# The guard under the sums of squares moved from VectorE to GpSimd, in front of the power that it guards

## The chip, the cores and the metric

The kernel runs on the 8 cores of one Trainium2 chip, one sequence of the batch on each, with no exchange between the cores. A core has five engines that work side by side: TensorE (PE, with its weight loads as PEld), VectorE (DVE), ScalarE (ACT), GpSimd (POOL) and SyncE (SP). Each runs its own list of instructions in order, and semaphores tie the lists together. The metric is the device time of the slowest core in microseconds. The kernel before takes 189.01 us, the median of 3 runs (188.89 to 189.67).

## The reference

The input is 8 sequences of 512 tokens with 128 features. Four residual blocks follow each other, each on a layer norm of x: a long convolution (order 2), a block of two transformer layers with local attention, a single-head attention, and a mixture of 8 experts with the top 2 chosen. The change touches the second block alone. What it computes there, per layer:

```python
h = shift_token(x)
q, k, v = split(h @ wqkv)                       # 8 heads of 64
l2norm = lambda t: t / clip(norm(t), 1e-12)     # over the 64 of a head
q, k = l2norm(q) * q_scale, l2norm(k) * k_scale
q, k = rotary_xpos(q, k)
x = x + local_attention(q, k, v) @ wo           # windows of 64, one window back
x = x + gated_gelu_mlp(layernorm(shift_token(x)))
```

The norm is never taken as such. For each token and head the kernel forms the sum of squares s, then max(s, 1e-24), and raises that to the power -0.5. The product with k is made on the keys; the one with q is applied later, as the scale of the exponential and in its offset. The max is the guard that this change moves: it stands for the clip at 1e-12.

## The kernel before

A core holds its sequence as 4 tiles of 128 tokens (t = 0 to 3) and walks both layers (l = 0, 1) tile by tile. Work is cut into stages, and the order of the stages on each of the four compute engines is a list written out by hand (`PROGRAM`): an engine's n-th `ssq`, say, is the n-th key of that stage's list of keys. There is no scheduler, so an engine does exactly what its list says, and waits where an input is late. A key is (l, t, n), with n = 1 for the keys of the attention and n = 0 for the queries; `KEYS_OF` puts n = 1 first.

One tile and one n goes through these stages:

- `qkv` (PE) makes the projection in a PSUM bank; `sq` (ACT, L862) squares it into the tile `sq`.
- `ssq` (DVE, L1132) sums the squares over the 64 of each of 8 heads into `ss[.., 0, ..]`, and then L1134 puts max(s, 1e-24) into `ss[.., 1, ..]`. L1134 waits for L1132 by the semaphore `ss`.
- `rope` (DVE, four operations of L1000) rotates q or k out of the same PSUM bank.
- `rn` (POOL, L1385) waits for `ss` and raises to the power -0.5 into `ss[.., 2, ..]`: one instruction on 128x8 elements, whose end is signalled by `rnorm`.
- `kr` (POOL, L1391) multiplies the rotated keys by that; it waits for `rnorm` and for the end of the rope.
- `qkt` (PE, L625) transposes, `sim` (PE, L632 and L647) forms the scores, `mx` (DVE) takes their maximum (L1168) and multiplies it by the queries' power (`nm`, an L1000 operation on 128x4 elements, waits for `rnorm`); `ex` (ACT, L899) makes the exponentials, `pt`, `av`, `nrm`, `ot`, `wo` (L657, L671, L1179, L679, L686) finish the attention, and `sh`, `fl`, `w1`, `w2` are the layer norm and the MLP.

GpSimd does other things in between, in the order of its own list: the low parts of the weights that are split in two (`split`, L1349, a subtraction of 128x512 elements, 9 of them after 35 us counting the smaller ones), powers of the layer norms (L1354, L1379: 128x2 elements), and a copy of 128x64 (L1375). The names in the rows of the trace are those of the tiles: L1000 is the line of a helper that records every tensor_tensor of VectorE, so its instructions are told apart by their tiles. `pack_filters` and `pack_dft` are buffers that were loaded for the first block and are used again for `t1` and `t2` of the rope.

Of the kernel before, what the change touches and what calls it, by code (L numbers as in the profile page):

```python
# [200 lines left out]
def banks_in(engine):  # L201
# [23 lines left out]
        "hT_lo": ("xT", 1), "hn_lo": ("fT", 1), "zT_lo": ("zT", 1), "ln_step": ("lnA", 3), "y_ready": ("lnB", 1),  # L225
        "bf_step": ("bf", 2), "bf_sb": ("bf", 2), "sd_diffs": ("sd", 1), "cv_m1": ("cvB", 1), "cv_m2": ("cvB", 1),
        "cvI_step": ("cvI", 2), "cv_in": ("cvI", 1), "cvC_step": ("cvC", 4), "cv_out": ("cvC", 1), "x1": ("xadd", 1),
        "rot": ("rope", 2), "ss": ("ssq", 2), "roped": ("rope", 1), "max": ("mx", 1), "nmax": ("mx", 1),
        "rden": ("nrm", 1), "o_sb": ("nrm", 1), "wo_y": ("wo", 1), "sh_step": ("sh", 3),
        "fl_sb": ("fl", 1), "glu": ("w1", 1), "ffn_y": ("w2", 1), "x2": ("add2", 1),  # L230
        "l1v_sb": ("l1p", 1), "sc_step": ("sc", 2 * TP), "nmax1": ("sc", 1), "den1": ("av1", 1), "rden1": ("av1", 2),
# [1 line left out]
        "scores": ("gate", 1),  # L233
        "gb_x": ("gb", 1), "ex_x": ("exB", 1),
    },
    "gpsimd": {"w_lo": ("split", 1), "ln_rs": ("lnA", 1), "rnorm": ("rn", 1), "kr": ("kr", 1), "edge": ("sh", 1), "y_b2": ("fl", 1),
               "ff_rs": ("sh", 1)},
}
EVENTS = {e: of for by in SIGNALS.values() for e, of in by.items()}
# [74 lines left out]
def build(nc, packs, x_dram, pack_dram, out):  # L314
# [4 lines left out]
    with ctx:  # L319
# [72 lines left out]
        fl = sb("fl", [P, T, D])  # L392
# [588 lines left out]
        def _(dve):  # L981
# [20 lines left out]
            for stage, key in program_of("vector"):  # L1002
# [120 lines left out]
                elif stage == "ssq":  # L1123
# [6 lines left out]
                        dve.wait_ge(sem["rnorm"], n_of("rnorm", (*earlier, n)))  # L1130
                    dve.wait_ge(sem["sq_sb"], n_of("sq_sb", key))
                    v.reduce_sum(ss[:, g4, 0, of_heads], sq[:, of_heads, :], AX).then_inc(sem["ss"], 1)  # L1132
                    dve.wait_ge(sem["ss"], n_of("ss", key, 1))
                    v.tensor_scalar(ss[:, g4, 1, of_heads], ss[:, g4, 0, of_heads], 1e-24, None, ALU.max).then_inc(sem["ss"], 1)  # L1134
                elif stage == "rope":

                    l, t, n = key
# [190 lines left out]
        def _(pool):  # L1328
# [14 lines left out]
            for stage, key in program_of("gpsimd"):  # L1343
                if stage == "split":

                    name, n = key
                    at = slice(n * SPLIT_PIECE, min((n + 1) * SPLIT_PIECE, SPLIT_COLS[name]))
                    pool.wait_ge(sem["w_hi"], n_of("w_hi", key))
                    g_.tensor_tensor(split[name][1][:, at], flat(w[name])[:, at], split[name][0][:, at].bitcast(f32),  # L1349
                                     ALU.subtract).then_inc(sem["w_lo"], 1)  # L1350
                elif stage == "lnA":
                    j, p = key
                    pool.wait_ge(sem["ln_step"], n_of("ln_step", key))
                    g_.tensor_tensor(rs[:, of_pair(p), 1], rs[:, of_pair(p), 0], neg_half[:, 0:TP],  # L1354
                                     ALU.pow).then_inc(sem["ln_rs"], 1)
                elif stage == "rope0":
                    rope_tables(0)
                elif stage == "fl" and key == (0, 0):
                    pool.wait_ge(loaded["ffn0"], LOADED)
                    pool.wait_ge(sem["fl_sb"], n_of("fl_sb", key))  # L1360
                    g_.tensor_tensor(y[:, of_pair(0), :], y[:, of_pair(0), :],
                                     w["b20"].unsqueeze(1).to_broadcast([P, TP, D]), ALU.add).then_inc(sem["y_b2"], 1)
                    rope_tables(1)
                elif stage == "fl":
                    l, p = key
                    pool.wait_ge(loaded[f"ffn{l}"], LOADED)
                    pool.wait_ge(sem["fl_sb"], n_of("fl_sb", key))
                    g_.tensor_tensor(y[:, of_pair(p), :], y[:, of_pair(p), :],
                                     w[f"b2{l}"].unsqueeze(1).to_broadcast([P, TP, D]), ALU.add).then_inc(sem["y_b2"], 1)
                elif stage == "sh":  # L1370
                    l, p = key
                    if p < PAIRS - 1:

                        pool.wait_ge(sem["wo_y"], n_of("wo_y", (l, TP * p + TP - 1)))
                        g_.tensor_copy(edge[:, l, :], y[:, TP * p + TP - 1, D // 2:]).then_inc(sem["edge"], 1)  # L1375
                    else:
                        pool.sem_inc(sem["edge"], 1)
                    pool.wait_ge(sem["sh_step"], n_of("sh_step", key))
                    g_.tensor_tensor(rs[:, of_pair(p), 1], rs[:, of_pair(p), 0], neg_half[:, 0:TP],  # L1379
                                     ALU.pow).then_inc(sem["ff_rs"], 1)  # L1380
                elif stage == "rn":
                    l, t, n = key
                    g4, of_heads = ring("sim", (l, t), 4), slice(n * HEADS, (n + 1) * HEADS)
                    pool.wait_ge(sem["ss"], n_of("ss", key))
                    g_.tensor_tensor(ss[:, g4, 2, of_heads], ss[:, g4, 1, of_heads], neg_half[:, 0:HEADS],  # L1385
                                     ALU.pow).then_inc(sem["rnorm"], 1)
                elif stage == "kr":
                    g4 = ring("sim", key, 4)
                    pool.wait_ge(sem["rnorm"], n_of("rnorm", (*key, 1)))
                    pool.wait_ge(sem["roped"], n_of("roped", (*key, 1)))  # L1390
                    g_.tensor_tensor(t1[g4][:, 1, :, :], t1[g4][:, 1, :, :],  # L1391
                                     ss[:, g4, 2, HEADS:].unsqueeze(2).to_broadcast([P, HEADS, DH]), ALU.mult).then_inc(sem["kr"], 1)
# [20 lines left out]
```

## Time and profile before

| | us |
|---|---|
| median of 3 runs (lowest, highest) | 189.01 (188.89, 189.67) |
| the profiled execution | 190.32 |
| its span on the slowest core | 187.9 |
| spans of the 8 cores | 185.5 to 187.9 |
| PE busy, DVE busy | 165.0 (88%), 139.0 (74%) |
| ACT busy, POOL busy | 107.5 (57%), 67.5 (36%) |
| chain that ended last: PE, DVE | 43%, 41% |
| chain that ended last: ACT, POOL | 3%, 2% |
| 16 powers of L1385 | 26.1 |
| 16 sums of L1132 | 10.9 |

The profile is of one execution; 2.4 us of its time lie outside the span. The busy shares are averages over stages that differ. The attention of the two layers lies at about 37 to 76 us and at 88 to 123 us, and there the slices of both VectorE and PE in the page read mostly 8 or 9 tenths. Lines are those of the kernel before throughout this part.

### The profile page before, as it was taken

How to read it: one execution, taken by the hardware profiler on the slowest of the kernel's cores; microseconds unless marked ns; L12 is line 12 of the kernel's file. 1: busy time of each engine (PE TensorE's matmuls, PEld its weight loads, DVE VectorE, ACT ScalarE, POOL GpSimd, SP SyncE). 2: the span in 40 equal slices, each digit the busy share in tenths (PEclk: the TensorE clock that was granted, in tenths of full speed). 3: DMA queues.
4: the chain of work that ended last, by engine and by line, in shares of the span. 5: the costliest groups of instructions: out<-in, count | busy, mean ns of one | idle time of the engine just before them, and what ended most of it. 6: DMA issues, size and time to landing. Idle time of an engine off the chain costs nothing.

```text
span 187.5 us, 4271 instructions; the slowest of 8 cores (185.5 to 187.9 us)
## 1 busy us (share of the span) xinstructions
PE 165.0 (88%) x1524; PEld 142.0 (76%) x1524; DVE 139.0 (74%) x456; ACT 107.5 (57%) x243; POOL 67.5 (36%) x66
## 2 busy tenths in 40 slices
PE   6799865998889797698999988797999699999995
PEld 6697764877657585696886857676988599799995
DVE  2734657589999988467999999967567955978363
ACT  2132640295499594873587949499337836845450
POOL 0200991149774808801735658332012110010000
PEclk9999997599999999999999999999999999999999
DMA  5999997022200100000010130100000000000100
GB/s 115 254 315 306 320 339 273 0 57 62 55 2 3 28 3 2 0 3 0 16 46 0 34 85 3 30 0 3 0 3 0 0 0 5 0 0 0 33 0 28
DMA packets 3814, 11.38 MB, mean 61 GB/s; under 512 B 465, under 2 KB 1746, under 8 KB 3410
## 3 DMA queue, kind: packets, MB, share of 16 engines
q1 hardware_dynamic: 3376, 10.79, 19.8%
q10 hardware_dynamic: 418, 0.33, 0.6%
q8 instruction: 12, 0.20, 0.4%
q14 instruction: 8, 0.07, 0.1%
HBM read 8.99 MB, written 0.26 MB: 49 GB/s over the span
## 4 chain that ended last, share of the span: by engine, by line
PE 43%; DVE 41%; issue 7%; ACT 3%; POOL 2%; DMA 2%; DVEq 0%; ACTq 0%; POOLq 0%
PE ps L791 8%; DVE ps L1000 7%; DVE t L1000 6%; DVE ss L1132 5%; DVE peak L1168 4%; PE ps L497 3%; PE ps L686 3%; DVE pack_dft L1000 3%; PE ps L494 3%; PE ps L495 3%; PE ps L723 2%; DVE arena L1000 2%; DMA x<-in_x 2%; PE ps L517 2%; DVE pack_filters L1000 2%
## 5 line engine op out<-in xcount | busy, mean ns | idle before, releaser
L1385 POOL TENSOR_TENSOR ss<-ss,neg_half 128x8 f32<-128x8 f32 x16 | 26.1, 1639 | 20.4 <-DVE ss L1134 20.3
L517 PE MATMUL ps<-still 128*128 128x256 f32 x136 | 23.7, 324 | 1.5 <-DVE qT L993 1.5
L899 ACT ACTIVATE spectra<-ps,nm,ss 128x128 f32<-128x128 f32 x64 | 23.4, 476 | 2.2 <-DVE nm L1000 2.2
L517 PEld LDWEIGHTS ps<-still 128*128 128x128 f32 x136 | 20.7, 222 | 2.1 <-DVE qT L993 1.5
L1354 POOL TENSOR_TENSOR rs<-rs,neg_half 128x2 f32<-128x2 f32 x8 | 5.7, 715 | 37.2 <-DVE rs L1000 37.1
L977 ACT ACTIVATE pack_experts<-ps,pack_experts 128x256 f32<-128x256 f32 x32 | 12.7, 475 | 9.8 <-PE ps L497 8.2
L791 PE MATMUL ps<-pack_experts 128*128 128x128 f32 x128 | 16.0, 277 | 0.0
L791 PEld LDWEIGHTS ps<-pack_experts 128*128 128x128 f32 x128 | 15.0, 192 | 0.1
L1132 DVE TENSOR_REDUCE ss<-sq 128x8 f32<-128x512 f32 x16 | 10.9, 680 | 1.8 <-ACT sq L862 1.7
L862 ACT ACTIVATE sq<-ps 128x512 f32<-128x512 f32 x16 | 9.7, 613 | 4.3 <-PE ps L490 4.2
L657 PE MATMUL ps<-pack_permute,spectra 128*128 128x128 f32 x64 | 9.9, 279 | 2.3 <-ACT spectra L899 2.2
L1323 DVE SCALAR_TENSOR_TENSOR x<-ps,lg,x 128x128 f32<-128x128 f32 x32 | 9.7, 345 | 2.3 <-PE ps L791 2.1
L487 PE MATMUL ps<-wqkv_hi,hT_hi 128*128 128x512 f32 x24 | 10.9, 452 | 0.4 <-ACT hT_hi L849 0.4
L1168 DVE TENSOR_REDUCE peak<-ps 128x4 f32<-128x512 f32 x16 | 10.9, 684 | 0.0
L490 PE MATMUL ps<-wqkv_hi,hT_lo 128*128 128x512 f32 x24 | 10.2, 427 | 0.5 <-DVE hT_lo L1000 0.4
L812 ACT ACT_TABLE_LOAD x7 | 9.0, 1283 | 2.5 <-issue 2.4
L657 PEld LDWEIGHTS ps<-pack_permute,spectra 128*128 128x128 f32 x64 | 7.1, 141 | 4.2 <-ACT spectra L899 3.9
L909 ACT COPY pT<-ps 128x512 f32<-128x512 f32 x16 | 9.5, 624 | 0.9 <-PE ps L657 0.9
L880 ACT COPY arena<-ps 128x512 f32<-128x512 f32 x8 | 4.8, 600 | 9.0 <-PE ps L625 9.0
L488 PE MATMUL ps<-wqkv_lo,hT_hi 128*128 128x512 f32 x24 | 9.9, 413 | 0.0
L671 PE MATMUL ps<-vskew,pT 128*64 128x65 f32 x128 | 9.1, 224 | 0.8 <-issue 0.7
L671 PEld LDWEIGHTS ps<-vskew,pT 128*64 128x64 f32 x128 | 8.1, 137 | 2.3 <-issue 2.1
(213 smaller groups left out, 466.5 us busy)
## 6 DMA issues: line engine op xcount, KB each, us to landing
pack_experts<-in_experts SPq DMA_DIRECT2D x1, 2120.0 KB, 27.0
vskew<-arena SPq DMA_DIRECT2D x14, 130.0 KB, 2.3
pack_attn<-in_attn SPq DMA_DIRECT2D x1, 1280.0 KB, 15.4
pack_ffn<-in_ffn SPq DMA_DIRECT2D x2, 601.0 KB, 19.2
pack_attn<-in_attn SPq DMA_DIRECT2D x1, 1152.0 KB, 19.9
pack_filters<-in_filters SPq DMA_DIRECT2D x1, 768.0 KB, 8.1
pack_dft<-in_dft SPq DMA_DIRECT2D x1, 704.0 KB, 10.1
pack_rope<-in_rope SPq DMA_DIRECT2D x1, 640.0 KB, 11.5
```

The costliest lines, as they stand in the source:

```text
L487: mm(o, acts[0], weights[0], start=True, stop=False)
L490: return mm(o, acts[1], weights[0], start=False, stop=True)
L517: last = mm(o[:, 0:CP], still[:, 0:P], still[:, 0:CP], start=True, stop=True)
L657: last = tr(o[:, j * P:(j + 1) * P], src[:, par, j, :], ident)
L671: last = mm(o[q, j * (DH + 1):(j + 1) * (DH + 1)], weights[:, par, j, q], values[:, t, 2 * j + par, :], start=True, stop=True)
L791: last = mm(o[:, n * D:(n + 1) * D], eh[ring("exA", key, 4)][:, c, n * P:(n + 1) * P], w["e_w2"][:, e, c, :], start=c == 0, stop=c == EH / ...
L899: last = activation(pr[g][:, par, j, :], o[:, j * FRAME:(j + 1) * FRAME], ACT.Exp, bias=nm[:, g, par, j:j + 1], scale=ss[:, ring("sim", (l ...
L977: activation(eh[ring("exA", key, 4)][:, c, :], bank(stage, key, "h")[:, c * CP:(c + 1) * CP], ACT.Relu, bias=w["e_b1"][:, e, c:c + 1]).the ...
L1000: return v.tensor_tensor(o, i0, i1, op)
L1132: v.reduce_sum(ss[:, g4, 0, of_heads], sq[:, of_heads, :], AX).then_inc(sem["ss"], 1)
L1168: v.tensor_reduce(peak[:, g, par, :], bank("sim", (l, t), par).rearrange("p (j k) -> p j k", k=FRAME), AX, ALU.max, negate=True).then_inc( ...
L1385: g_.tensor_tensor(ss[:, g4, 2, of_heads], ss[:, g4, 1, of_heads], neg_half[:, 0:HEADS], ALU.pow).then_inc(sem["rnorm"], 1)
```

## The change

The guard of L1134 is no longer done by VectorE. GpSimd does the same operation on the same elements, right in front of the power, and between the two it waits on a new semaphore, `ss_least`. VectorE's `ssq` is now one instruction with one increment of `ss`. No list in `PROGRAM` is altered. All tiles, sizes and the other engines' instructions are as they were.

```diff
@@ SIGNALS
-        "rot": ("rope", 2), "ss": ("ssq", 2), "roped": ("rope", 1), "max": ("mx", 1), "nmax": ("mx", 1),
+        "rot": ("rope", 2), "ss": ("ssq", 1), "roped": ("rope", 1), "max": ("mx", 1), "nmax": ("mx", 1),
-    "gpsimd": {"w_lo": ("split", 1), "ln_rs": ("lnA", 1), "rnorm": ("rn", 1), ...
+    "gpsimd": {"w_lo": ("split", 1), "ln_rs": ("lnA", 1), "ss_least": ("rn", 1), "rnorm": ("rn", 1), ...
@@ vector, stage ssq
                     v.reduce_sum(ss[:, g4, 0, of_heads], sq[:, of_heads, :], AX).then_inc(sem["ss"], 1)
-                    dve.wait_ge(sem["ss"], n_of("ss", key, 1))
-                    v.tensor_scalar(ss[:, g4, 1, of_heads], ss[:, g4, 0, of_heads], 1e-24, None, ALU.max).then_inc(sem["ss"], 1)
@@ gpsimd, stage rn
                     pool.wait_ge(sem["ss"], n_of("ss", key))
+                    g_.tensor_scalar(ss[:, g4, 1, of_heads], ss[:, g4, 0, of_heads], 1e-24, None, ALU.max).then_inc(
+                        sem["ss_least"], 1)
+                    pool.wait_ge(sem["ss_least"], n_of("ss_least", key))
                     g_.tensor_tensor(ss[:, g4, 2, of_heads], ss[:, g4, 1, of_heads], neg_half[:, 0:HEADS],
                                      ALU.pow).then_inc(sem["rnorm"], 1)
```

VectorE's list around the sums for tiles 1 and 2 of layer 0, before. A row is a line of the kernel, the operation, what it writes and reads, the size, and the semaphores that it waits for (`t` is the rope's result, `peak` the maxima of the scores).

```order
L1000 TENSOR_TENSOR ps<-ps,rope_c 128x512 [waits rot]
L1000 TENSOR_TENSOR t<-ps,t 128x512 [waits rot]
L1132 TENSOR_REDUCE ss<-sq 128x8 [waits sq_sb]
L1134 TENSOR_SCALAR ss<-ss 128x8 [waits ss]
L1168 TENSOR_REDUCE peak<-ps 128x4 [waits sim_ps]
L1000 TENSOR_TENSOR nm<-peak,ss 128x4 [waits rnorm,max]
```

The same place after the change:

```order
L1000 TENSOR_TENSOR ps<-ps,rope_c 128x512 [waits rot]
L1000 TENSOR_TENSOR t<-ps,t 128x512 [waits rot]
L1132 TENSOR_REDUCE ss<-sq 128x8 [waits sq_sb]
L1166 TENSOR_REDUCE peak<-ps 128x4 [waits sim_ps]
L1000 TENSOR_TENSOR nm<-peak,ss 128x4 [waits rnorm,max]
```

The guard is gone between the sum and the maximum, at all 16 places, and the operation behind it does not wait for the sum. GpSimd's list from the power of the keys of tile 0 to those of the queries of tile 0 and the keys of tile 1 in layer 0, before (`pack_filters` and `t` are the rotated keys, `wqkv_lo` a part of the split weights):

```order
L1385 TENSOR_TENSOR ss<-ss,neg_half 128x8 [waits ss]
L1391 TENSOR_TENSOR pack_filters<-pack_filters,ss 128x512 [waits roped,rnorm]
L1349 TENSOR_TENSOR wqkv_lo<-pack_attn,wqkv_hi 128x512 [waits w_hi]
L1385 TENSOR_TENSOR ss<-ss,neg_half 128x8 [waits ss] x2
L1391 TENSOR_TENSOR t<-t,ss 128x512 [waits roped,rnorm]
```

And after:

```order
L1383 TENSOR_SCALAR ss<-ss 128x8 [waits ss]
L1386 TENSOR_TENSOR ss<-ss,neg_half 128x8 [waits ss_least]
L1392 TENSOR_TENSOR pack_filters<-pack_filters,ss 128x512 [waits roped,rnorm]
L1347 TENSOR_TENSOR wqkv_lo<-pack_attn,wqkv_hi 128x512 [waits w_hi]
L1383 TENSOR_SCALAR ss<-ss 128x8 [waits ss]
L1386 TENSOR_TENSOR ss<-ss,neg_half 128x8 [waits ss_least]
L1383 TENSOR_SCALAR ss<-ss 128x8 [waits ss]
L1386 TENSOR_TENSOR ss<-ss,neg_half 128x8 [waits ss_least]
L1392 TENSOR_TENSOR t<-t,ss 128x512 [waits roped,rnorm]
```

Each power has a guard in front of it and waits for it; what follows on GpSimd stands in the same order. The lists of PE, ACT and SP are the same.

## Rows read from the trace of the kernel before

**Rows 1.** Spans of the cores: core, us from first to last instruction, mean TensorE clock.

```profile
core 0: 185.6 us, clock 1.000
core 1: 187.9 us, clock 0.982
```

**Rows 2.** Busy us of the engines in two stretches, of 38.50 and 35.00 us.

```profile
37.50:76.00 38.50, 33.14 (x378) 25.89 (x376) 35.46 (x88) 27.50 (x63) 25.26 (x21) 0.99 0.11 26
...
88.00:123.00 35.00, 31.76 (x349) 25.35 (x348) 33.63 (x81) 24.76 (x55) 19.72 (x16) 1.00 0.12 29
```

**Rows 3.** Line L1134: duration ns min/median/max, first and last start.

```profile
L1134 DVE TENSOR_SCALAR ss<-ss x16: 171/171/173, 38.2 to 122.0; 128x8 f32<-128x8 f32 x16
```

**Rows 4.** VectorE in order of time around one guard: start us, us, what.

```profile
49.26 0.69 DVE L1000 TENSOR_TENSOR t<-ps,t 128x512 f32<-128x512 f32 x1
49.87 0.67 DVE L1132 TENSOR_REDUCE ss<-sq 128x8 f32<-128x512 f32 x1
50.58 0.17 DVE L1134 TENSOR_SCALAR ss<-ss 128x8 f32<-128x8 f32 x1
50.66 0.68 DVE L1168 TENSOR_REDUCE peak<-ps 128x4 f32<-128x512 f32 x1
```

**Rows 5.** Chain that ended last, at its guards: start us, us, what.

```profile
39.49 0.04 DVE ss L1134
...
71.92 0.18 DVE ss L1134
...
72.17 1.65 POOL ss L1385
...
115.01 0.04 DVE ss L1134
```

**Rows 6.** GpSimd in order of time, layer 0.

```profile
0.74 0.10 POOL L1330 MEMSET neg_half<- 128x8 f32 x1 [0.29 <-POOLq L1401]
...
50.83 1.64 POOL L1385 TENSOR_TENSOR ss<-ss,neg_half 128x8 f32<-128x8 f32 x1 [0.57 <-DVE ss L1134]
...
56.20 1.04 POOL L1391 TENSOR_TENSOR t<-t,ss 128x512 f32<-128x512 f32 x1 [0.28 <-DVE t L1000]
...
71.37 0.69 POOL L1379 TENSOR_TENSOR rs<-rs,neg_half 128x2 f32<-128x2 f32 x1 [1.66 <-DVE rs L1000]
72.17 1.64 POOL L1385 TENSOR_TENSOR ss<-ss,neg_half 128x8 f32<-128x8 f32 x1
73.78 2.50 POOL L1349 TENSOR_TENSOR e_w_lo<-pack_experts,e_w_hi 128x512 fp32r<-128x512 f32 x2
```

**Rows 7.** Line L1375, GpSimd's copy: duration ns min/median/max.

```profile
L1375 POOL COPY edge<-y x2: 236/236/236, 69.5 to 125.1; 128x64 f32<-128x64 f32 x2
```

**Rows 8.** VectorE in order of time, at three products nm and one start of fl.

```profile
51.38 0.16 DVE L1000 TENSOR_TENSOR nm<-peak,ss 128x4 f32<-128x4 f32 x1
...
56.69 0.57 DVE L1000 TENSOR_TENSOR nm<-peak,ss 128x4 f32<-128x4 f32 x1
...
72.10 0.32 DVE L1206 TENSOR_SCALAR fl<-y,mv,rs 128x64 f32<-128x64 f32 x1
...
74.28 0.79 DVE L1000 TENSOR_TENSOR nm<-peak,ss 128x4 f32<-128x4 f32 x1 [0.53 <-POOL ss L1385]
```

**Rows 9.** GpSimd in order of time, layer 1, up to the last tile's keys.

```profile
113.37 1.64 POOL L1385 TENSOR_TENSOR ss<-ss,neg_half 128x8 f32<-128x8 f32 x1 [2.20 <-DVE ss L1134]
115.26 1.64 POOL L1385 TENSOR_TENSOR ss<-ss,neg_half 128x8 f32<-128x8 f32 x1 [0.25 <-DVE ss L1134]
116.86 1.28 POOL L1349 TENSOR_TENSOR e_w_lo<-pack_experts,e_w_hi 128x512 fp32r<-128x512 f32 x1
118.10 1.04 POOL L1391 TENSOR_TENSOR t<-t,ss 128x512 f32<-128x512 f32 x1
```

**Rows 10.** TensorE in order of time, behind those keys.

```profile
119.19 1.09 PE L625 MATMUL ps<-pack_permute,t 128*128 128x128 f32 x8 [0.86 <-POOL t L1391]
120.58 0.66 PE L679 MATMUL ps<-pack_permute,t 128*128 128x128 f32 x4 [0.29 <-DVE t L1000]
```

More of the change, by code:

```diff
@@ L235 @@
     },
-    "gpsimd": {"w_lo": ("split", 1), "ln_rs": ("lnA", 1), "rnorm": ("rn", 1), "kr": ("kr", 1), "edge": ("sh", 1), "y_b2": ("fl", 1),
+    "gpsimd": {"w_lo": ("split", 1), "ln_rs": ("lnA", 1), "ss_least": ("rn", 1), "rnorm": ("rn", 1), "kr": ("kr", 1), "edge": ("sh", 1), "y_b2": ("fl", 1),
                "ff_rs": ("sh", 1)},
```

## The prediction

> **What bounds the kernel now.** I read the spans first, then the busy times by stretch, the chain of waits, and each engine in order of time around the guard. The slowest core is core 1 with a span of 187.9 us; its profiled execution took 190.32 us, so 2.4 us lie around the span. Core 0 has 185.6 us, at a mean clock of 1.000 against 0.982 [rows 1]. That difference lies ahead of 38 us, in the page's row of the clock, and the change is behind it.
>
> The guards run from 38.2 to 122.0 us [rows 3], that is in the attention of the two layers. There VectorE is busy for 35.46 of 38.50 us and 33.63 of 35.00 us, 92% and 96%. TensorE has 33.14 and 31.76, and some of that is filler; GpSimd has 25.26 and 19.72, so it has room on average [rows 2]. The chain agrees: through both stretches it runs mostly along VectorE, and it holds 14 of the 16 guards, the first at 39.49 and the last at 115.01 [rows 5]. The two that it leaves out are the one at 38.2, behind which VectorE waits for ScalarE's next square, and the last, at 122.0. So an instruction less on VectorE should shorten the time, as long as the engines that feed it keep up. From 123 us on the chain goes over the other engines, and I take what has been won by then as kept.
>
> **What one guard costs VectorE.** The guard lasts 171 ns, all 16 alike [rows 3]. What it costs is told by starts. With it the sum starts at 49.87, the guard at 50.58 and the maximum at 50.66: 0.79 us from the sum to the maximum. Without it the maximum waits for nothing of the sum, and then it should follow as the sum itself follows the rope's last operation: 49.87 - 49.26 = 0.61 us behind an operation of 0.69 [rows 4]. The sum is about as long, 0.67. So a guard costs 0.79 - 0.61 = 0.18 us. From below it is 0.08, the distance from the guard's start to the next (if the maximum were still held until the sum has ended); from above 0.20, its 0.17 with the wait in front. I take 0.18, since the rows show this very pair of neighbours.
>
> The Trainium skill's page "VectorE: DVE Perf Modes", section "The DRAIN you can't avoid", first says that the next operation does not start before the pipe is empty, whatever the semaphores, and then that one which is not held starts earlier. Here it does start earlier, 0.08 before the end that the row gives [rows 4]. By the first rule the sum would go by 0.08 to 0.1 a guard and come out near 0.8 us.
>
> **What it costs GpSimd.** Call d the time from the start of the new guard to the start of the power. No tensor_scalar of GpSimd and no wait for its own semaphore is in this trace. Neighbours: a fill of 128x8 lasts 0.10 [rows 6], a copy of 128x64 0.236 [rows 7], a power of 128x2 0.69 [rows 6], a product of 128x512 1.04 [rows 9]. I take 0.15 for the guard, between the first two, since 8 elements of a simple operation are nearer to these than to a power. For the hand-over I take 0.10: from VectorE's guard, which ends at 50.75, to the power at 50.83 it is 0.08 across engines [rows 4, 6]. So d is 0.25, with 0.10 (a fill, no gap) and 1.04 + 0.10 as the ends. Before, the sum's end was followed by 0.03 of wait, 0.17 of guard and 0.08 of hand-over, 0.28 in all; now by 0.08 + d = 0.33. Where GpSimd is idle, a power therefore starts only 0.05 later against its sum, and the sums come earlier. Where it is not idle, each guard adds all of d.
>
> **Layer 0, 38 to 76 us.** Six guards of the chain lie ahead of 70 us: 6 x 0.18 = 1.08 us. I took VectorE's inputs one by one (squares, scores, results of the attention) and found each there more than 1 us earlier, or driven by VectorE itself, but for two places:
> - At 56.69 the product nm lasts 0.57 instead of 0.16, and ends as GpSimd's product on the keys (56.20 + 1.04 = 57.24) does [rows 6, 8]. That one starts after GpSimd's previous work, which comes some 0.6 earlier, and nm would be ready 0.72 earlier: 0.12 lost.
> - At 71.92 nothing is won. VectorE's fl starts at 72.10 only because GpSimd's power of the layer norm runs from 71.37 to 72.06 [rows 6, 8]. Worse, the power of the last queries, which nm at 74.28 waits for, started at 72.17, just as GpSimd came free. Now the guard goes in between: about 72.10 + 0.25 = 72.35, 0.18 later against the rest.
>
> Left are 1.08 - 0.12 - 0.18 = 0.78 us. The two subtractions at 73.78 then hold nm up as before (its 0.79 us end with the first of them), only shifted [rows 6, 8].
>
> **Layer 1, 88 to 123 us.** Seven guards: 7 x 0.18 = 1.26 us. The place that gives some back is the last keys. GpSimd does two powers, a subtraction and the product, at 113.37, 115.26, 116.86 and 118.10, the last three without a pause [rows 9], and TensorE has waited 0.86 us for the product when it starts at 119.19 [rows 10]. After the change the first power starts at 113.37 - 5 x 0.18 + 0.05 = 112.52, ends at 114.16, the next guard and power run to 114.16 + 0.25 + 1.64 = 116.05, the subtraction and the product to 118.29: 0.85 earlier than the 119.14 of before. TensorE's transposes then end 0.85 earlier, at 119.43, and the step behind them, which waited for VectorE at 120.58 [rows 10], starts there: 1.15 earlier, and not 1.26. So 1.26 - 0.11 = 1.15 us are left.
>
> **The sum.** 0.78 + 1.15 = 1.93 us. At four places in layer 1 (the MLP's last product, the residual sum, the low part of the next tokens, the scores of tile 0) VectorE has only 0.2 to 0.4 us until it meets its inputs, and part of what it wins is used up there; I take 0.2 off and round to 1.7. The profiled execution of 190.32 would be 188.6, and the median of 189.01 becomes 187.3.
>
> **The rivals.**
> - *The gain is mostly absorbed.* TensorE has 5.4 and 3.2 us of idle time in the two stretches [rows 2], and its path and ScalarE's exponentials lie close beside VectorE's. For it speaks that they are almost as busy; against it that their waits there end with VectorE's results. If one half of the 14 places leads nowhere, with 0.12 + 0.18 + 0.11 lost as above, 1.26 - 0.41 = 0.85 us remain, at worst some 0.3: 188.2 to 188.7.
> - *GpSimd becomes the bound, slower.* The price is d, the place are the runs of GpSimd without a pause: at 72 us, and from 113 to 119. In layer 0 the sum is 1.08 - 0.12 - (d - 0.07), in layer 1 the product on the keys comes 0.85 - 2 x (d - 0.25) earlier, of which the step at 120.58 sees 0.30 more. That is 1.03 - d and 1.65 - 2 x d; together they reach zero at d of about 0.9. At the upper end, d = 1.14, they give -0.11 and -0.63, and every other pair of powers behind each other (44.3, 60.3, 101.0 us) loses as well, for which I put 0.5: 1.2 us slower, 190.2. Only the product of 64 times the elements speaks for such a d, and the fill and the copy against it.
> - *The first guard pays once for its code.* A first call that costs more than the later ones would show in a first copy longer than the second; both last 236 ns [rows 7]. The price that matters is the slack of the first keys, about 3 us by the order in time of GpSimd and TensorE: a one-time cost of X gives 187.3 + (X - 3), and slower than before from X = 4.7 on. The Trainium skill's "GPSIMD Engine Reference", section "Instruction dispatch", has about 6 us for the first call of a freshly loaded function; by that figure this would be 190.3, an estimate.
> - *The guard locks VectorE out of SBUF.* GpSimd's products and subtractions do hold nm up [rows 6, 8]; if the guard did so, each time for at most d, the operation hit would have to be one with both inputs in SBUF. Right behind the sum none stands: they are the rope, the maxima or the reciprocals, which read PSUM. And nm at 51.38 lasts its usual 0.16 in the middle of a power that runs from 50.83 to 52.47 [rows 6, 8]. What it would cost is within the first rival's 188.2. The Trainium skill's "SBUF — State Buffer" has the pair of ports that the two share locked for the whole instruction. The trace agrees for products and subtractions, not for the power; by the rule, all nm that meet one of the new guards would wait too.
>
> **How the numbers follow.** The forecast, 1.2 to 2.6 us faster (186.4 to 187.8): 0.64. Absorbed: 0.25, of which two fifths still come out over 0.5% faster. GpSimd as the bound: 0.05. Code paid once: 0.03. Locked out, at no measurable change: 0.03. A measurement of this kernel tells about 0.5%, 0.95 us, from no change: faster is below 188.1, slower above 190.0. So faster 0.64 + 0.10 = 0.74, the same 0.15 + 0.03 + 0.02 = 0.20, slower 0.06. The upper end of d and the absorbed case reach to 188.7, and I take that; the lower end is 14 x 0.20 = 2.8 us less 0.2, 186.4.
>
> **What would show it.** In the profile after: L1134 gone from VectorE and its busy time down by 2.7 us; 0.61 us from a sum's start to the next operation where it was 0.79; 16 new rows of GpSimd of 0.10 to 0.24, and powers of the same 1.64; the power at 72.17 at about the same distance behind the layer norm's plus d; the product on the last keys some 0.85 us earlier; TensorE at the transposes of 119.19 still waiting for it. The prediction is wrong if VectorE's new idle time before the sums, the maxima or the ropes grows by more than 1 us, if a guard of GpSimd with its hand-over takes over 0.5 us, or if the first of them is much longer than the others.

## The result and the profile after

| | median us | lowest, highest | runs |
|---|---|---|---|
| before | 189.69 | 188.88, 191.51 | 18 |
| after | 188.44 | 187.90, 189.31 | 18 |

The ratio is 0.9932, 95% interval 0.991 to 0.9955. So the change makes the kernel about 1.25 us faster (0.7%; the interval is 0.9 to 1.7 us), where 1.7 us were predicted. The time lies in the predicted range, at its upper side: 187.3 was forecast from a median of before of 189.01, and over these 18 runs before has 189.69. Some executions, of any kernel, run a few per cent longer on the cores of one half of the chip: the medians of the experiments below have them in, the ratios and the two columns on the cores leave them out, and of the profiles only that of both shows such an execution. The profiled execution took 188.70 us, 1.6 less than before's 190.32. The rows of the page that answer to the table of before (busy us, share of the span, instructions):

```profile
PE 164.8 (89%) x1524; PEld 142.2 (76%) x1524; DVE 137.5 (74%) x440; ACT 107.1 (58%) x243; POOL 71.8 (39%) x82
...
PE 43%; DVE 30%; POOL 9%; issue 7%; DMA 5%; ACT 3%; SPq 1%; DVEq 0%; POOLq 0%; ACTq 0%
```

VectorE works 1.5 us less than before (2.7 less in its 16 guards, but some of its products now last longer, see below), and GpSimd 4.3 us more. In the chain that ended last VectorE's share fell from 41% to 30%, and GpSimd's rose from 2% to 9%.

The spans of four of after's cores (core, us, mean TensorE clock), to be held against [rows 1]:

```profile
core 0: 186.0 us, clock 0.982
...
core 4: 184.3 us, clock 1.000
core 5: 185.5 us, clock 0.991
core 6: 185.0 us, clock 0.991
```

Cores differ by as much as the change is worth, and they follow the clock. Core 0 of after and core 1 of before have the same one, and the same slice of it is low (0.77 from 25 to 40 us); below they are compared in order of time. The two stretches of [rows 2], after, core 0 (start:end, us, busy us and count of PE, PEld, DVE, ACT and POOL, clock, DMA share, GB/s):

```profile
37.50:76.00 38.50, 32.67 (x378) 25.67 (x377) 35.46 (x83) 28.33 (x66) 28.34 (x31) 1.00 0.11 26
88.00:123.00 35.00, 32.60 (x365) 26.85 (x363) 32.76 (x74) 26.52 (x60) 22.52 (x24) 1.00 0.12 29
```

In layer 1 VectorE is busy for 0.87 us less. In layer 0 its busy time is the same 35.46 although the guards are gone, 1.4 us of work: other work has become longer, or has moved into the stretch.

**The new instruction.** GpSimd's guard, after (line, duration ns min/median/max, first and last start), and behind it GpSimd in order of time at the place of [rows 6]:

```profile
L1383 POOL TENSOR_SCALAR ss<-ss x16: 238/241/243, 37.8 to 119.7; 128x8 f32<-128x8 f32 x16
```

```profile
49.75 0.24 POOL L1383 TENSOR_SCALAR ss<-ss 128x8 f32<-128x8 f32 x1
50.07 1.65 POOL L1386 TENSOR_TENSOR ss<-ss,neg_half 128x8 f32<-128x8 f32 x1
51.78 0.24 POOL L1383 TENSOR_SCALAR ss<-ss 128x8 f32<-128x8 f32 x1
```

The guard lasts 0.24 us and the power starts 0.08 after its end, so d is 0.32. The first of the 16 is as short as the others. VectorE at the same place, which answers to [rows 4]:

```profile
48.82 0.67 DVE L1132 TENSOR_REDUCE ss<-sq 128x8 f32<-128x512 f32 x1
49.41 0.68 DVE L1166 TENSOR_REDUCE peak<-ps 128x4 f32<-128x512 f32 x1
...
50.93 0.16 DVE L1000 TENSOR_TENSOR nm<-peak,ss 128x4 f32<-128x4 f32 x1
51.01 0.68 DVE L1132 TENSOR_REDUCE ss<-sq 128x8 f32<-128x512 f32 x1
51.81 0.69 DVE L1166 TENSOR_REDUCE peak<-ps 128x4 f32<-128x512 f32 x1
```

From the sum to the maximum it is 49.41 - 48.82 = 0.59 us instead of 0.79, so a guard is worth 0.20. But at 51.01 it is again 0.80. The chain of after names the reason (start us, us, what):

```profile
50.73 1.10 PE ps L647 x32
51.83 0.68 DVE peak L1166
```

The maximum at 51.81 starts as TensorE's scores end: this guard is worth nothing.

**Where layer 0's gain goes.** From 14 us on, up to the first sum, the two cores lie 0.48 us apart (37.49 and 37.01). At the second sum it is 0.65 (38.77 and 38.12): in after TensorE is back at its full clock one matmul earlier (the third of the projection's lasts 0.47 us, before 0.63), and that is not the change. From there the distance grows by 0.2 with a guard, five times, to 1.63 at 61.4 us (61.43 before, 59.80 after, the same pair of operations on t). Then it falls twice. The first time is at 64 us, VectorE and GpSimd of after:

```profile
63.57 0.68 DVE L1166 TENSOR_REDUCE peak<-ps 128x4 f32<-128x512 f32 x1
64.29 0.62 DVE L1000 TENSOR_TENSOR nm<-peak,ss 128x4 f32<-128x4 f32 x1
64.83 0.68 DVE L1166 TENSOR_REDUCE peak<-ps 128x4 f32<-128x512 f32 x1
...
63.88 1.02 POOL L1347 TENSOR_TENSOR l_w_lo<-pack_l,l_w_hi 128x392 fp32r<-128x392 f32 x1
```

and of before, core 1:

```profile
65.92 0.17 DVE L1000 TENSOR_TENSOR nm<-peak,ss 128x4 f32<-128x4 f32 x1
66.00 0.69 DVE L1168 TENSOR_REDUCE peak<-ps 128x4 f32<-128x512 f32 x1
...
64.78 1.02 POOL L1349 TENSOR_TENSOR l_w_lo<-pack_l,l_w_hi 128x392 fp32r<-128x392 f32 x1
```

Before, nm came 0.12 us after the subtraction l_w_lo had ended (64.78 + 1.02 = 65.80). After, VectorE is 1.63 us earlier and GpSimd only 0.90, so nm starts in the middle of the subtraction and ends with it, at 64.91. That is 0.46 us (1.63 to 1.17). The second time is at 72 us, after, VectorE, then GpSimd, then TensorE:

```profile
72.96 1.16 DVE L1000 TENSOR_TENSOR nm<-peak,ss 128x4 f32<-128x4 f32 x1 [0.40 <-POOL ss L1386]
74.04 0.68 DVE L1166 TENSOR_REDUCE peak<-ps 128x4 f32<-128x512 f32 x1
74.76 0.58 DVE L1000 TENSOR_TENSOR nm<-peak,ss 128x4 f32<-128x4 f32 x1
75.26 0.41 DVE L1000 TENSOR_TENSOR hn_lo<-ps,hn_hi 128x256 fp32r<-128x256 f32 x1
...
70.19 0.70 POOL L1377 TENSOR_TENSOR rs<-rs,neg_half 128x2 f32<-128x2 f32 x1 [1.66 <-DVE rs L1000]
70.86 0.24 POOL L1383 TENSOR_SCALAR ss<-ss 128x8 f32<-128x8 f32 x1
71.19 1.67 POOL L1386 TENSOR_TENSOR ss<-ss,neg_half 128x8 f32<-128x8 f32 x1
72.82 2.50 POOL L1347 TENSOR_TENSOR e_w_lo<-pack_experts,e_w_hi 128x512 fp32r<-128x512 f32 x2
...
75.73 0.39 PE L497 MATMUL ps<-hn_lo,w_hi 128*128 128x256 f32 x1 [1.76 <-DVE hn_lo L1000]
```

The power waits behind the new guard, and the two subtractions e_w_lo hold both nm until they end, the first for 1.16 us and the second for 0.58. From 1.19 the distance falls to 0.96. TensorE, which needs hn_lo, waits 1.76 us; before it was 1.52. Layer 0 has given 0.95 - 0.65 = 0.30 us.

**Layer 1.** Here all eight guards pay about 0.2 each (0.13 to 0.23): 0.95 grows to 2.54 at 122 us. Then the last queries and keys give back 0.35. GpSimd, TensorE and VectorE of after, which answer to [rows 9, 10]:

```profile
115.18 1.28 POOL L1347 TENSOR_TENSOR e_w_lo<-pack_experts,e_w_hi 128x512 fp32r<-128x512 f32 x1
116.42 1.04 POOL L1392 TENSOR_TENSOR t<-t,ss 128x512 f32<-128x512 f32 x1
...
117.52 1.09 PE L625 MATMUL ps<-pack_permute,t 128*128 128x128 f32 x8 [1.11 <-POOL t L1392]
118.44 0.60 PE L679 MATMUL ps<-pack_permute,t 128*128 128x128 f32 x4
...
120.67 0.69 DVE L1166 TENSOR_REDUCE peak<-ps 128x4 f32<-128x512 f32 x1 [0.30 <-PE ps L647]
121.77 0.16 DVE L1000 TENSOR_TENSOR nm<-peak,ss 128x4 f32<-128x4 f32 x1 [0.41 <-POOL ss L1386]
```

The product on the keys comes 118.10 - 116.42 = 1.68 earlier on the clock of the trace, 0.73 earlier once the 0.95 are taken off (predicted 0.85). TensorE waits 1.11 for it, the scores come late, and the maximum at 120.67 waits for them. From there to the end the distance stays at 2.19. Layer 1 has given 1.24 us.

**Two cores at the full clock.** The pair above had lost clock ahead of 38 us. VectorE of before, core 0, and of after, core 4, both at 1.000:

```profile
34.48 0.60 DVE L1028 TENSOR_SCALAR y<-x,mv,rs 128x128 f32<-128x128 f32 x2
37.38 0.76 DVE L1000 TENSOR_TENSOR pack_dft<-ps,rope_s 128x256 f32<-128x256 f32 x2
78.20 0.18 DVE L1179 RECIPROCAL rden<-ps 128x4 f32<-128x4 f32 x1 [2.78 <-PE ps L671]
123.49 0.23 DVE L1192 BATCH_NORM_STATS2 st<-y 128x6 f32<-128x64 f32 x1 [0.75 <-PE ps L698]
```

```profile
34.73 0.60 DVE L1028 TENSOR_SCALAR y<-x,mv,rs 128x128 f32<-128x128 f32 x2
37.34 0.76 DVE L1000 TENSOR_TENSOR pack_dft<-ps,rope_s 128x256 f32<-128x256 f32 x2
78.08 0.18 DVE L1177 RECIPROCAL rden<-ps 128x4 f32<-128x4 f32 x1 [2.79 <-PE ps L671]
122.11 0.23 DVE L1190 BATCH_NORM_STATS2 st<-y 128x6 f32<-128x64 f32 x1 [0.75 <-PE ps L698]
```

After starts 0.25 us behind here. The distance goes from -0.25 to 0.04 at the first tile: its second square is ready in time on these cores, while on the pair above the second sum waits for it, and so the tile's two guards pay 0.29 together. It is 0.12 behind layer 0 and 1.38 behind layer 1. So at the full clock layer 0 gives 0.37 us and layer 1 1.26, 1.63 in all.

### The profile page after: what moved, and what is told of

Read it like the earlier page. It is cut to its first block, busy times and chain, and to the rows that moved or that the text cites. A ratio compares the mean times of both kernels' runs of the same rounds, so it can differ in the third digit from the quotient of the medians.

```text
span 186.0 us, 4271 instructions; the slowest of 8 cores (184.0 to 186.0 us)
## 1 busy us (share of the span) xinstructions
PE 164.8 (89%) x1524; PEld 142.2 (76%) x1524; DVE 137.5 (74%) x440; ACT 107.1 (58%) x243; POOL 71.8 (39%) x82
## 4 chain that ended last, share of the span: by engine, by line
PE 43%; DVE 30%; POOL 9%; issue 7%; DMA 5%; ACT 3%; SPq 1%; DVEq 0%; POOLq 0%; ACTq 0%
PE ps L791 8%; DMA pack_dft<-in_dft 5%; DVE ps L1000 5%; POOL ss L1386 4%; DVE peak L1166 4%; DVE t L1000 4%; PE ps L497 4%; PE ps L686 3%; PE ps L494 3%; PE ps L495 3%; DVE pack_dft L1000 3%; PE ps L723 2%; DVE ss L1132 2%; DVE arena L1000 2%; DVE pack_attn L1214 2%
## 5 line engine op out<-in xcount | busy, mean ns | idle before, releaser
L1386 POOL TENSOR_TENSOR ss<-ss,neg_half 128x8 f32<-128x8 f32 x16 | 26.7, 1667 | 1.3
L657 PE MATMUL ps<-pack_permute,spectra 128*128 128x128 f32 x64 | 10.1, 280 | 2.3 <-ACT spectra L899 2.2
L657 PEld LDWEIGHTS ps<-pack_permute,spectra 128*128 128x128 f32 x64 | 7.1, 141 | 4.4 <-ACT spectra L899 4.2
```

Source lines behind the costliest of these rows:

```text
L657: last = tr(o[:, j * P:(j + 1) * P], src[:, par, j, :], ident)
```

## The experiments

Where an edit is shown, the lines with a minus are those of the changed kernel, if not said otherwise. All kernels are timed against before, after as told above, and the others in three groups with medians of before of 189.95 (after_again to twice), 189.69 (only_l0 to held) and 189.62 (the rest). So kernels of different groups are better compared by their ratios than by their medians. Since the clock moves the cores' spans, two columns are added that all compared runs of a kernel give together: the share of its cores that kept TensorE at the full clock through the whole run (a mean clock of 0.999 or 1.000), and the median span of these cores. Over 54 runs of before they are 52% and 185.6 us.

| kernel | median us | ratio to before (95%) | cores at full clock | their span, us |
|---|---|---|---|---|
| after | 188.44 | 0.9932 (0.991, 0.9955) | 38% of 144 | 184.0 |
| after_again | 187.96 | 0.991 (0.9877, 0.9942) | 43% of 88 | 184.0 |
| no_guard | 187.09 | 0.9851 (0.9808, 0.9895) | 44% of 48 | 182.8 |
| both | 191.62 | 1.0085 (1.005, 1.012) | 5% of 88 | 186.5 |
| twice | 191.91 | 1.0119 (1.0066, 1.0172) | 0 of 40 | none |
| only_l0 | 190.10 | 1.0018 (0.9983, 1.0053) | 38% of 96 | 185.3 |
| only_l1 | 188.46 | 0.9931 (0.9908, 0.9955) | 53% of 72 | 184.5 |
| lw_early | 188.79 | 0.9951 (0.9921, 0.9981) | 54% of 80 | 183.5 |
| held | 187.46 | 0.9888 (0.9848, 0.9928) | 48% of 48 | 183.0 |
| filled | 187.42 | 0.988 (0.9845, 0.9914) | 67% of 48 | 184.0 |
| one_kept | 187.93 | 0.9911 (0.988, 0.9943) | 50% of 64 | 183.8 |
| lw_held | 187.02 | 0.9866 (0.9835, 0.9897) | 55% of 40 | 182.5 |
| kept_lw_held | 186.76 | 0.9883 (0.9837, 0.9928) | 50% of 48 | 182.5 |

### The whole change again, and each half of the move alone

**after_again** is the changed kernel once more, in one group with the next three.

> The changed kernel once more, beside the others of this group. Both theories: 0.993 of before, about 1.3 us faster, since nothing differs from the kernel that was measured. In its profile the product nm of tile 2 in layer 0 lasts 0.62 us again, and the second part of the span gives 1.2 us.

1.7 us faster than before by the ratio, 1.1 to 2.3 by its interval, which agrees with the first measurement (the medians are 2.0 apart). Cores at the full clock are 185.6 - 184.0 = 1.6 us faster.

**no_guard** leaves the guard out on both engines, so it drops the lower bound of the sums.

```diff
-                    g_.tensor_scalar(ss[:, g4, 1, ...], ss[:, g4, 0, ...], 1e-24, None, ALU.max).then_inc(sem["ss_least"], 1)
-                    pool.wait_ge(sem["ss_least"], n_of("ss_least", key))
-                    g_.tensor_tensor(ss[:, g4, 2, ...], ss[:, g4, 1, ...], neg_half[...], ALU.pow)
+                    g_.tensor_tensor(ss[:, g4, 2, ...], ss[:, g4, 0, ...], neg_half[...], ALU.pow)
```

> The guard is left out on both engines: GpSimd raises the bare sums to the power -0.5. Theory A (VectorE gives 0.20 us for each of 14 guards, and GpSimd's guard and hand-over of 0.33 us take back part of it at three places): the subtraction l_w_lo ends before nm of tile 2 (0.46 us back), the power at 72 us starts 0.3 us earlier, the last keys 0.6 us earlier; 2.0 to 2.3 us faster than before. Rival B (the guard costs nothing on GpSimd, and the gain that fell short was absorbed by TensorE and ScalarE): the same as the changed kernel, 1.3 us faster than before.

2.8 us faster than before, by the ratio and at the full clock; 2.0 to 2.3 were expected. VectorE's part of the move is worth 2.8 us, and GpSimd's costs 184.0 - 182.8 = 1.2 us of it.

**both** keeps VectorE's guard and adds GpSimd's (against before):

```diff
+                    g_.tensor_scalar(ss[:, g4, 0, ...], ss[:, g4, 1, ...], 1e-24, None, ALU.max).then_inc(sem["ss_least"], 1)
+                    pool.wait_ge(sem["ss_least"], n_of("ss_least", key))
```

> VectorE keeps its guard as before the change, and GpSimd does one more in front of its power, with the wait. Theory A: the cost on GpSimd alone; 0.26 us at 72 us, 0.4 us where the subtraction l_w_lo then meets nm of tile 2, 0.3 us at the last keys of layer 1: 0.8 to 1.1 us slower than before. Rival B: the same as before, within 0.2 us.

At the full clock it is 186.5 - 185.6 = 0.9 us slower than before, as the first theory expected, though that stands on 4 of its 88 cores; its time is 1.6 slower by the ratio (0.85%), more than expected. Of its cores only 5% keep the full clock. That was the first sign that a longer chain on GpSimd does something to TensorE's clock.

**twice** gives GpSimd two guards in a row:

```diff
+                    pool.wait_ge(sem["ss_least"], n_of("ss_least", key, 1))
+                    g_.tensor_scalar(ss[:, g4, 0, ...], ss[:, g4, 1, ...], 1e-24, None, ALU.max).then_inc(sem["ss_least"], 1)
```

> The changed kernel with a second guard and a second wait on GpSimd in front of each power, 0.33 us more each. Theory A: 0.33 us more at 72 us, up to 0.4 us more at nm of tile 2, and 0.66 us more at the last keys, of which TensorE sees 0.5: 0.9 to 1.3 us slower than the changed kernel, so about as long as before. Rival B: as the changed kernel.

The second guard lasts 0.23 us. The time was 3.5 to 4 us over after's, not 0.9 to 1.3: a miss. No core kept the full clock. Of two cores with the same clock (one late drop each), the one of twice loses 1.8 us against the one of after_again by the end of the attention, 1.2 in layer 0 and 0.6 in layer 1 (cores 1 of both, the distance at the start of the program taken off). So 0.32 us more in front of each power costs more than the first 0.32 did (1.2). The rest goes with the clock, as every core of its profile drops behind layer 0 (see below); how much of it the clock takes wasn't measured by itself.

### Layer by layer

**only_l0** and **only_l1** move the guard in one layer and leave it on VectorE in the other (`l == 0` or `l == 1` around GpSimd's two lines, the opposite around VectorE's).

> The guard is moved to GpSimd in layer 0 alone, the 8 guards of layer 1 stay on VectorE. Theory A (the two profiles, read by stretches): 0.3 us faster than before. Rival B (each half of the guards gives half): 0.65 us faster.

> The guard is moved in layer 1 alone. Theory A: 1.2 us faster than before, nearly all of the change's gain. Rival B: 0.65 us faster.

At the full clock layer 0 alone is 0.3 us faster and layer 1 alone 1.1, close to the 0.30 and 1.24 read from the traces; together they make 1.4 of the 1.6. But layer 0's 0.3 us don't show in its time (ratio 1.0018, and 0.3 us is less than its interval can tell): it has fewer cores at the full clock than before, 38% against 52%. only_l1 keeps 53%, and its time equals that of the whole change. So all of this change that shows in the time is layer 1's.

### The two operations that hold nm up

**lw_early** has GpSimd do l_w_lo earlier, in a pause ahead of the two powers and the product that stood before it:

```diff
-        lnA lnA rope0 split ... rn kr split rn rn kr split rn rn split kr split rn
-        rn kr split sh rn split split fl sh ...
+        lnA lnA rope0 split ... rn kr split rn rn kr split rn rn split kr split split rn
+        rn kr sh rn split split fl sh ...
```

> The changed kernel with one unit of GpSimd's list moved: the subtraction l_w_lo stands in the pause of 2.4 us ahead of the powers of tile 2's queries, no longer ahead of nm of tile 2. Theory A (that subtraction holds the pair of SBUF ports while nm waits): nm lasts 0.16 us instead of 0.62, and the time is 0.4 to 0.5 us below the changed kernel's, 1.7 us below before. Rival B (nm was long for another reason, or its delay led nowhere): the same as the changed kernel.

The nm of 64 us, core 0 of lw_early:

```profile
64.33 0.16 DVE L1000 TENSOR_TENSOR nm<-peak,ss 128x4 f32<-128x4 f32 x1
```

0.16 us instead of 0.62. At the full clock the kernel is 184.0 - 183.5 = 0.5 us faster than after, what the first theory expected. Its time doesn't show it: by the ratio it is 0.9 us below before, not 1.7 (the median over the runs of the slowest core's span is 185.8 us, as in after). In its profile TensorE still waits 1.76 us for hn_lo, and two cores lose clock behind it.

**held** lets the two subtractions e_w_lo wait for the second of the nm they blocked:

```diff
+                    if key == ("e_w1", 0):
+                        pool.wait_ge(sem["nmax"], n_of("nmax", (0, 3, 1)))
```

> The changed kernel, with the two subtractions e_w_lo that follow the power at 72 us held back until both products nm of tile 3 in layer 0 are done (a wait for their semaphore). Theory A (the subtractions take the ports just ahead of nm, whose 1.16 and 0.58 us are waits): nm lasts 0.16 us twice, and the exponentials of tile 3 start 0.9 us earlier; 0.8 to 1.2 us faster than the changed kernel. Rival B (TensorE and ScalarE are late there by other chains): the same as the changed kernel. If the late subtractions delay the rope tables of layer 1 or the residual sum with the second bias, it is slower.

VectorE and GpSimd, core 0 of held:

```profile
72.10 0.16 DVE L1000 TENSOR_TENSOR nm<-peak,ss 128x4 f32<-128x4 f32 x1
72.18 0.42 DVE L1000 TENSOR_TENSOR hn_lo<-ps,hn_hi 128x256 fp32r<-128x256 f32 x1
...
72.41 2.52 POOL L1349 TENSOR_TENSOR e_w_lo<-pack_experts,e_w_hi 128x512 fp32r<-128x512 f32 x2 [1.24 <-DVE nm L1000]
```

Both nm last 0.16 us, TensorE's wait for hn_lo is down to 0.38, no core drops behind it, and the time is 2.1 us below before by the ratio. At the full clock it is 1.0 us below after. It was not only the guard's own 0.23 that was lost at 72 us: with the subtractions out of the way, before's own loss there goes as well.

### Is it the pause that costs the clock?

The stretch of 72 to 90 us on two cores of after_again, 0 and 2 (columns as in the stretches above), and then TensorE of core 0 in order of time, with four matmuls L657 ahead of the drop and four in it:

```profile
72.00:90.00 18.00, 15.71 (x128) 13.60 (x127) 11.18 (x36) 11.46 (x24) 6.98 (x9) 0.91 0.01 1
72.00:90.00 18.00, 15.39 (x159) 13.30 (x159) 11.92 (x37) 12.32 (x26) 8.15 (x10) 1.00 0.01 3
```

```profile
74.24 0.39 PE L497 MATMUL ps<-hn_lo,w_hi 128*128 128x256 f32 x1 [1.76 <-DVE hn_lo L1000]
74.82 0.60 PE L657 MATMUL ps<-pack_permute,spectra 128*128 128x128 f32 x4
76.31 1.05 PE L657 MATMUL ps<-pack_permute,spectra 128*128 128x128 f32 x4
```

On core 0 the granted clock falls to the 1.2 GHz level behind the 1.76 us wait, and TensorE's matmuls take up to twice as long until about 79 us. VectorE's next reciprocal then waits 3.95 us for TensorE; on cores that keep 2.4 GHz it is 2.79. So a drop costs 1.16 us. By the pause that TensorE makes for hn_lo, and the number of the 8 cores of a profile whose clock of 72 to 90 us is 0.91:

| kernel | pause, us | cores that drop |
|---|---|---|
| held, filled, lw_held | 0.35 to 0.39 | 0, 0, 0 |
| no_guard | 1.40 | 0 |
| before, only_l1, one_kept | 1.52 | 0, 0, 0 |
| after, after_again, only_l0, lw_early | 1.76 | 2, 4, 4, 2 |
| both | 1.93 | 5 |
| twice | 2.14 | 8 |

These are counts from one profile each, and the pause goes along with the rest of the kernel. With the same 1.76 us, 10 of the 16 cores that had kept the full clock from 25 to 40 us drop, and 2 of the 16 that had not.

The runs without a profile bear on it too. A core that has only the late drop has a mean clock of 0.991 and a span about 1.0 to 1.5 us over those at the full clock (cores 6 and 5 of after). Cores with 0.991 and a span more than 0.9 over are 5% in before, 17%, 18% and 21% in after, after_again and only_l0, 40% in both, and 3% in only_l1. lw_early, with its pause of 1.76 us, has 6% of them and 54% of its cores at the full clock, so the runs bear the pause out in three kernels of the four. Two runs vary it by other means.

**filled** is the changed kernel in which TensorE repeats six times, while it waits, the two matmuls that it has just done (`again` is 6 at the first hn_lo, and 0 after):

```diff
+                for _ in range(again):
+                    mm(o, weights[0], acts[0], start=True, stop=False)
+                    mm(o, weights[1], acts[0], start=False, stop=True)
```

> The changed kernel, but at the first MLP product of layer 0 TensorE repeats its first two matmuls six times (into the same bank, overwritten by the real ones) while it waits for hn_lo at 74 us, so that its pause there is about 0.4 us and not 1.76. Nothing else differs, and GpSimd's chain is as in the changed kernel. Theory C (the guard's 0.24 us on GpSimd lengthens that pause from 1.52 to 1.76 us, behind which 2 to 4 of 8 cores fall to the 1.2 GHz clock for 4 us and lose 1.2 us): no core shows a clock below 1.00 between 72 and 90 us, and the median is 0.3 to 0.8 us below the changed kernel's. Rival D (the drop has another cause, such as the total load of the chip): as many cores drop as in the changed kernel, and the time is the same.

Nothing else moves: nm still lasts 1.16 us, and hn_lo comes as late as in after. TensorE, core 0 of filled, in order of time, and then the stretch:

```profile
74.18 0.39 PE L502 MATMUL ps<-hn_lo,w_hi 128*128 128x256 f32 x1 [0.35 <-DVE hn_lo L1005]
```

```profile
72.00:90.00 18.00, 16.78 (x144) 14.55 (x144) 12.28 (x38) 11.63 (x25) 8.11 (x9) 1.00 0.01 2
```

No core drops there. Over its runs 67% of the cores keep the full clock, against 38% and 43% in after, 4% show the late drop by the measure above, against 17% and 18%, and the span of the cores at the full clock is unchanged at 184.0. This is what a pure effect of the clock looks like, and it shows that the drop hangs on the pause. By the ratios its time is 0.6 to 1.0 us below after's; since the intervals of the ratios overlap, that gain in time is likely and not shown.

The rows show the clock at one of its two levels, 1.2 or 2.4 GHz, and a fall behind a pause in TensorE's work. The Trainium skill's "TensorE: Matmul & The Clock Gate", Part 1, describes it so: the low level is the default and activity releases it. This case agrees, with 1.05 us for what takes 0.60 behind the pause, and none of that where the pause is filled.

**one_kept** leaves one guard on VectorE, that of the last queries of layer 0, where [rows 6] have GpSimd without a pause at 72.17:

```diff
+                    if key == (0, 3, 0):
+                        dve.wait_ge(sem["ss"], n_ss(key, 1))
+                        v.tensor_scalar(ss[:, g4, 1, ...], ss[:, g4, 0, ...], 1e-24, None, ALU.max).then_inc(sem["ss"], 1)
```

> The changed kernel, but the one guard of the queries of tile 3 in layer 0 stays on VectorE, where it lies behind a wait for GpSimd anyway. Theory C: the pause of TensorE is 1.4 to 1.52 us again, no core drops in its clock there, the products nm of tile 3 come 0.25 us earlier; 0.5 to 1.0 us below the changed kernel. Rival D: 0.2 us below it, with as many cores dropping.

At the full clock 183.8, 0.2 below after: the queue at 72 us is worth that much. The pause of TensorE is back at 1.52 us, and no core drops in the profile. By the ratio (0.9911) its time is that of after_again and 0.4 us below after's; that the clock returns part of it fits the profile, and 6% of cores with the late drop over its runs, but the times can't tell.

### Put together

**lw_held** is lw_early and held in one, **kept_lw_held** adds one_kept.

> Both moves on GpSimd together: the subtraction l_w_lo in the earlier pause, and the two e_w_lo held until nm of tile 3 is done. Theories A and C: the 0.46 us at nm of tile 2 and the 1.1 us of the held subtractions add up, since no clock is lost between them; 1.5 us below the changed kernel, 2.6 us below before. Rival B: as the kernel with the held subtractions alone, 2.1 us below before.

> Both moves on GpSimd, and the guard of the queries of tile 3 in layer 0 on VectorE. Theory A: the power at 72 us starts 0.25 us earlier, and with it nm and the exponentials: 0.2 us below the kernel with both moves. Rival B: the same as that.

2.6 and 2.9 us below before by the medians (1.3% and 1.2% by the ratios), and 1.5 below after at the full clock (182.5 for both). They can't be told apart (0.2 us was expected between them), so with the subtractions moved no difference shows from where that one guard is done. These are the fastest of all versions that compute the same thing. no_guard, with no guard at all, has 182.8. What was not tried is guard and power in one instruction of GpSimd, and the two moves of subtractions with the guards left on VectorE.

## Why the prediction came out as it did

- **VectorE's guard at 0.18 us: right**, a little low. It is 0.20, the upper bound, and the pair of neighbours in [rows 4] was the right thing to read. The next operation starts 0.08 before the end of the sum's row (48.82 + 0.67 = 49.49, and 49.41). The Trainium skill's "VectorE: DVE Perf Modes", section "The DRAIN you can't avoid", has first that it waits for the empty pipe; the trace does not agree, and agrees with what it has next, that an operation which is not held starts earlier.
- **d at 0.25: mis-sized**, 0.32. The guard took 0.24 and not the 0.15 that I put between the fill and the copy; the hand-over took 0.08 (0.10 estimated). Its 0.24 is the copy's duration [rows 7], though the copy moves 64 elements and the guard 8. And each power lasts 0.03 longer.
- **Layer 0 at 0.78 us: the step that failed.** It gave 0.30 (0.37 at the full clock). The term 6 x 0.18 became 5 x 0.20, as the guard of 51 us meets TensorE's scores: I had found each of VectorE's inputs "there more than 1 us earlier", and before had these scores 0.5 us earlier (51.44 + 1.10 = 52.54, and the maximum at 53.05). The 0.12 at 56.69 didn't come. The 0.18 at 72 us came as 0.23. And a term was missing, the largest: 0.46 for the nm at 64 us that runs into l_w_lo. I had checked the nm that were already held up, not those that were just clear of a subtraction; this one was clear by 0.12 us.
- **Layer 1 at 1.15 us: close** (1.24), by luck: two errors cancel. Eight guards pay 0.20 each, 1.59 instead of 7 x 0.18 = 1.26; but the last keys give back 0.35 and not 0.11. With d at 0.32 and not 0.25 the product is 0.73 earlier and not 0.85, and the scores behind it are then waited for, a wait that the sum did not have.
- **The sum at 1.7 us: near for cores at the full clock**, which gained 1.6 us (185.6 to 184.0; 0.37 + 1.26 = 1.63 by the pair of cores). The agreement is luck in part: the 0.2 taken off for layer 1 wasn't lost there, and stands in for half of what layer 0 missed. The time of the run gained 1.25. Its interval reaches to 1.7, so this measurement alone doesn't set the two apart. What speaks for a real loss is that fewer cores kept the full clock, 38% against 52%, and that more of them show the late drop, 17% against 5%. The prediction took TensorE's clock for something that lies ahead of the change ([rows 1] and the text behind them) and had no step for it; 0.24 us more of pause brought it in.
- *The gain is mostly absorbed:* true of layer 0, where 0.30 of 1.0 us remained, and false of layer 1. It named TensorE's path and the exponentials; what did most was GpSimd with nm.
- *GpSimd becomes the bound:* false, at a d of 0.32. But twice shows that the price grows faster than the line 1.03 - d and 1.65 - 2 x d: with 0.64 in front of the power (2 x 0.32) nothing is left of the gain, 1.8 us less than after's at the same clock where the line has 1.0, and with the clock it is 1.2% slower than before. I had put the turn at 0.9.
- *The first guard pays once:* false. The first lasts as long as the others, 238 to 243 ns. The Trainium skill's 6 us for the first call of a freshly loaded function, in "GPSIMD Engine Reference", section "Instruction dispatch", are not in this trace.
- *The guard locks VectorE out:* not put to the test, as no nm of after overlaps a guard on any core, but its mechanism decided layer 0. At 50.93 an nm of 0.16 lies inside a power (50.07 to 51.72), so the power doesn't hold it; the subtractions do, until they end. The Trainium skill's "SBUF — State Buffer", section "SBUF: two separate sides", has the pair of ports locked for the whole instruction: the trace agrees for the subtractions (nm 0.62 and 1.16) and not for the power.

## What to carry to other kernels

When work leaves a busy engine, everything on it moves earlier against the other engines; so list not only the operations that collide now, but those that are clear by less than the shift, and move the long ones out of the way (here that was worth 1.5 us, about as much as the change itself). Price a small, simple GpSimd operation by the nearest measured one of its kind and not by its elements (0.24 us for 8 of them as for 64; a power is another kind, 0.70 for 2 and 1.64 for 8), and read whether it sits where GpSimd has no pause. Look at how long TensorE waits at the places that the change touches, since here a quarter of a microsecond more went with a drop that costs a core 1.16 us; compare cores at the same clock to see what a change does itself.

## What the runs showed of the hardware

- A 128x8 tensor_scalar of GpSimd lasts 0.24 us, the same as its copy of 128x64, and the next instruction that waits for its semaphore starts 0.08 us later.
- A small product of VectorE with both inputs in SBUF (0.16 us) that meets a subtraction of GpSimd with two inputs of 128x392 or 128x512 lasts until that one ends, up to 1.16 us; in the middle of a power of 128x8 it lasts its 0.16.
- Behind a pause of TensorE of 1.76 us 12 of 32 cores fall to the 1.2 GHz level, and the drop costs 1.16 us; at 1.52 none of 24 cores did, at 1.93 5 of 8, at 2.14 all 8. With the same 1.76 both happen, so the pause alone doesn't decide: of the cores that had kept the full clock from 25 to 40 us 10 of 16 drop, of the others 2 of 16. Matmuls repeated in the pause, which cut it to 0.35, left none of 8 to drop.
